# Attention in three windows: the middle window's scores masked from the largest by VectorE, both heads at once

## The diff under test

The scores of the middle window are no longer made by TensorE. It makes the largest window's alone, for both heads of a unit in one bank where they fit in 512 columns, and otherwise one head a bank: 96 chunks an image. ScalarE and VectorE split these into halves. VectorE then multiplies the halves of both heads by a mask, in fp16 and in one instruction a unit, one unit late, to get the middle window's. GpSimd masks the smallest window's from the largest's, both heads at once. There are five slots for units instead of four, the middle window's products with v come one place later and the smallest's three places earlier, and a third of the loads that stack k for the scores go away.

```diff
@@ -48,7 +48,7 @@
+PSUM_MASKED, MASKED = 0, (1, 2)
 FORBID = -57344.0
...
@@ -1521,7 +1522,7 @@
-        RING, SLOTS = 5, 4
+        RING, SLOTS = 5, 5
...
@@ -1540,23 +1541,19 @@
         def width(w, u):
             return widths[w][u]
 
-        def at_slot(w, u):
-
-            return (0, width(0, u), 2 * HALF)[w]
-
-        def pieces(n, m):
-
-            return [(0, n + m)] if n + m <= 512 else [(0, n), (n, n + m)]
-
-        in_unit = [pieces(width(0, u), width(1, u)) for u in range(NU)]
-        first_chunk = [2 * sum(map(len, in_unit[:u])) for u in range(NU + 1)]
+
+        AT = (0, HALF, 2 * HALF)
+        tall = {w: sum(window_reach(S // WINDOWS[w])) + RB for w in MASKED}
+        mask_at = {1: 0, 2: tall[1] * S}
 
         def chunks(u):
 
-            return in_unit[u]
-
-        def chunk_at(u, e=0, i=0):
-            return first_chunk[u] + (e and e * len(in_unit[u])) + i
+            return [(0, 2)] if 2 * width(0, u) <= 512 else [(0, 1), (1, 2)]
+
+        first_chunk = [sum(len(chunks(x)) for x in range(u)) for u in range(NU + 1)]
+
+        def chunk_at(u, i=0):
+            return first_chunk[u] + i
 
         NCH = chunk_at(NU)
...
@@ -1590,7 +1587,7 @@
 
         def lag(w):
 
-            return 2 * RING - 1 if w == MASKED else RING - 1
+            return RING - 1 + w
...
@@ -1616,6 +1613,16 @@
 
         def zero(b):
             return isinstance(b, int) and b == 0
+
+        def slot(b, u):
+            return (NU * b + u) % SLOTS
+
+        def masked(w, u):
+
+            p, h, t = units[u]
+            lo, _ = rows(w, h, t)
+            at = mask_at[w] + (lo - (RB * t - window_reach(S // WINDOWS[w])[1])) * S
+            return width(w, u), at, (lo - rows(0, h, t)[0]) * S, AT[w]
...
+        mask = sb("mask", [BP, (tall[1] + tall[2]) * S], F16)
         raw = sb("raw", [128, 2, NW, HALF])
         num = sb("num", [128, 2, NW, HALF])
         recb = sb("recb", [128, 2, NW, HALF])
...
@@ -1780,20 +1791,16 @@
             pool.partition_all_reduce(most[:], maxes[:], 128, ABSMAX).then_inc(k.s_wmax, 1)
             pool.wait_ge(k.s_const, since(80))
 
-            def smallest(b, u, e):
-
-                p, h, t = units[u]
-                m = width(MASKED, u)
+            def smallest(b, u):
+
+                m, at, of, to = masked(2, u)
                 if not m:
                     return
-                lo, _ = rows(MASKED, h, t)
-                of = at_slot(1, u) + (lo - rows(1, h, t)[0]) * S
-                at, into = (lo - (RB * t - low2)) * S, at_slot(MASKED, u)
-                pool.wait_ge(k.s_lo, since(NCH * b + chunk_at(u, e + 1)))
+                pool.wait_ge(k.s_lo, since(NCH * b + chunk_at(u + 1)))
                 if not zero(b) or u >= SLOTS:
-                    pool.wait_ge(k.s_av2, since(freed(b, MASKED, u)))
-                pool.tensor_tensor(sm[:, u % SLOTS, e, :, into:into + m], sm[:, u % SLOTS, e, :, of:of + m],
-                                   mask[:, at:at + m].unsqueeze(1).broadcast_to([BP, 2, m]), ALU.mult
+                    pool.wait_ge(k.s_av2, since(freed(b, 2, u)))
+                pool.tensor_tensor(sm[:, slot(b, u), :, to:to + m], sm[:, slot(b, u), :, of:of + m],
+                                   mask[:, at:at + m].unsqueeze(1).broadcast_to([BP, 4, m]), ALU.mult
                                    ).then_inc(k.s_smp, 1)
...
@@ -1901,13 +1907,25 @@
                     dve.scalar_tensor_tensor(v[:, :, e, 1, 0:HD], vf[:, :, e * HD:(e + 1) * HD], V_UP,
                                              v[:, :, e, 0, 0:HD], ALU.mult, ALU.subtract).then_inc(k.s_vlo, 1)
 
-            def low(b, u, e):
-                for i, (a, z) in enumerate(chunks(u)):
-                    n = chunk_at(u, e, i)
+            def low(b, u):
+                for i, (e, f) in enumerate(chunks(u)):
+                    n, m = chunk_at(u, i), width(0, u)
                     dve.wait_ge(k.s_hi, since(NCH * b + n + 1))
-                    dve.scalar_tensor_tensor(sm[:, u % SLOTS, e, 1, a:z], ring[0:BP, place(n) % RING, 0:z - a],
-                                             0.0, sm[:, u % SLOTS, e, 0, a:z], ALU.max, ALU.subtract
+                    dve.scalar_tensor_tensor(sm[:, slot(b, u), 2 + e:2 + f, 0:m], of_heads(place(n) % RING, f - e, m),
+                                             0.0, sm[:, slot(b, u), e:f, 0:m], ALU.max, ALU.subtract
                                              ).then_inc(k.s_lo, 1)
+
+            def middle(b, u):
+
+                m, at, of, to = masked(1, u)
+                if not m:
+                    return
+                dve.wait_ge(k.s_lo, since(NCH * b + chunk_at(u + 1)))
+                if not zero(b) or u >= SLOTS:
+                    dve.wait_ge(k.s_av1, since(freed(b, 1, u)))
+                dve.tensor_tensor(sm[:, slot(b, u), :, to:to + m], sm[:, slot(b, u), :, of:of + m],
+                                  mask[:, at:at + m].unsqueeze(1).broadcast_to([BP, 4, m]), ALU.mult
+                                  ).then_inc(k.s_mid, 1)
...
@@ -1933,8 +1951,9 @@
                 for u in range(NU):
                     if u in Y_AT and not first:
                         y_sum(b - 1, Y_AT.index(u), place_of(u) % RING)
-                    for e in range(2):
-                        low(b, u, e)
+                    low(b, u)
+                    if u:
+                        middle(b, u - 1)
...
@@ -2048,15 +2067,15 @@
                         if g >= 0 or not first:
                             sums(b, g, w)
 
-            def high(b, u, e, first):
-                if not e and (not zero(b) or u >= SLOTS):
+            def high(b, u, first):
+                if not zero(b) or u >= SLOTS:
                     act.wait_ge(k.s_av0, since(freed(b, 0, u)))
-                    act.wait_ge(k.s_av1, since(freed(b, 1, u)))
-                    act.wait_ge(k.s_smp, since(2 * freed(b, MASKED, u)))
-                for i, (a, z) in enumerate(chunks(u)):
-                    n = chunk_at(u, e, i)
+                    act.wait_ge(k.s_mid, since(freed(b, 1, u)))
+                    act.wait_ge(k.s_smp, since(freed(b, 2, u)))
+                for i, (e, f) in enumerate(chunks(u)):
+                    n, m = chunk_at(u, i), width(0, u)
                     act.wait_ge(k.s_s, since(NCH * b + n + 1))
-                    act.activation(sm[:, u % SLOTS, e, 0, a:z], ring[0:BP, place(n) % RING, 0:z - a], ACT.Relu
+                    act.activation(sm[:, slot(b, u), e:f, 0:m], of_heads(place(n) % RING, f - e, m), ACT.Relu
                                    ).then_inc(k.s_hi, 1)
                     sums_at(b, place(n), first)
...
@@ -2152,33 +2170,26 @@
                 elif other_in[was] in V_AT and not last:
                     pe.wait_ge(k.s_vf, since(NB * (b + 1) + V_AT.index(other_in[was]) + 1))
 
-            def score(b, u, e, i):
+            def score(b, u, i):
 
 
                 p, h, t = units[u]
-                head, (a, z) = 2 * p + e, chunks(u)[i]
-                bank = ring[0:BP, place(chunk_at(u, e, i)) % RING]
-                first = True
-                for w in PSUM_MASKED:
-                    at, row = at_slot(w, u), rows(w, h, t)[0]
-                    lo, hi = max(a, at), min(z, at + width(w, u))
-                    if lo < hi:
-                        of = row * S + lo - at
-                        for c, d in SIDES:
-                            mm = pe.matmul(bank[c:d, lo - a:hi - a], stacks[:, 0, head, t * BP + c:t * BP + d],
-                                           stacks[:, 1 + w, head, of:of + hi - lo], start=first, stop=True,
-                                           skip_group_check=True)
-                        first = False
-                for w in PSUM_MASKED:
-                    at, row = at_slot(w, u), rows(w, h, t)[0]
-                    up, down = window_reach(S // WINDOWS[w])
+                row, m = rows(0, h, t)[0], width(0, u)
+                up, down = window_reach(S // WINDOWS[PSUM_MASKED])
+                bank, (e0, e1) = ring[0:BP, place(chunk_at(u, i)) % RING], chunks(u)[i]
+                for e in range(e0, e1):
+                    for c, d in SIDES:
+                        mm = pe.matmul(bank[c:d, (e - e0) * m:(e - e0 + 1) * m],
+                                       stacks[:, 0, 2 * p + e, t * BP + c:t * BP + d],
+                                       stacks[:, 1, 2 * p + e, row * S:row * S + m], start=e == e0, stop=True,
+                                       skip_group_check=True)
+                for e in range(e0, e1):
                     for side, edge in ((0, RB * t - down), (1, RB * t + up + 1)):
-                        lo = max(a, at, at + (edge - row) * S)
-                        hi = min(z, at + width(w, u), at + (edge + RB - 1 - row) * S)
+                        lo, hi = max(0, (edge - row) * S), min(m, (edge + RB - 1 - row) * S)
                         if lo < hi:
-                            of = lo - at + (row - edge) * S
```

(63 more changed lines are left out.)

## What the kernel has to compute

```python
WINDOWS = (1, 2, 4)
...
q = jax.nn.sigmoid(q)
k = jax.nn.sigmoid(k)
v = v / jnp.maximum(jnp.linalg.norm(v, axis=1, keepdims=True), 1e-12)
Ik = _integral(k)
Ikv = _integral(jnp.einsum('bfhw,bghw->bfghw', k, v))
outs = []
for w in WINDOWS:
    ws = Hh // w
    wk = _box(Ik, ws, Hh, Ww)
    wkv = _box(Ikv, ws, Hh, Ww)
    attn = jnp.einsum('bdhw,bdfhw->bfhw', q, wkv)
    norm = jnp.einsum('bdhw,bdhw->bhw', q, wk)
    attn = attn / (norm[:, None] + 1e-06)
    outs.append(attn.reshape(b, C, Hh, Ww))
o = jnp.concatenate(outs, axis=1)
return jnp.einsum('bchw,oc->bohw', o, Wout) + bout[None, :, None, None]
```

## Baseline

| what | value |
|---|---|
| time before, median of 3 | 4974.15 us (4971.47 to 4975.98) |
| the profiled execution | 4964.13 us, span 4962.2 us |
| busy over the span | PE 89%, DVE 53%, ACT 45%, POOL 13% |
| scores in the trace (tile a_sm) | VectorE's from 3754.3 to 4919.0 us, GpSimd's from 3755.4 to 4918.3 us |
| granted TensorE clock, whole span | 0.951 |

### Profiler output for the unedited kernel

The page is one execution under the profiler, slowest core; times in us unless marked ns, Lnnn a source line. Parts: engine busy times, 40 slices in busy tenths (PEclk is TensorE's granted clock), DMA queues, the critical chain, the costliest instruction groups (busy, mean ns, idle before and its releaser), DMA issues. The chain is left out here.

```text
span 4962.2 us, 107246 instructions
## 1 busy us (share of the span) xinstructions
PE 4418.2 (89%) x45688; PEld 3376.6 (68%) x45688; DVE 2652.1 (53%) x4275; ACT 2238.8 (45%) x4153; POOL 637.2 (13%) x756
## 2 busy tenths in 40 slices
PE   4499999999999957799999999999977888888876
PEld 2298988988989824566666766667655665656655
DVE  5644444444444166535444354443537777877775
ACT  4634334334334156424333343333327666666664
POOL 0000000000000000000000000000004545454554
PEclk9799999999999978899999999999988999999998
DMA  4322222222222053312213121131213333323331
GB/s 168 85 64 75 81 66 75 75 73 75 68 74 78 22 191 106 96 45 87 62 55 101 45 87 62 55 98 48 87 38 87 89 85 93 86 67 89 91 88 50
DMA packets 166259, 392.92 MB, mean 79 GB/s; under 512 B 39334, under 2 KB 108438, under 8 KB 161612
## 3 DMA queue, kind: packets, MB, share of 16 engines
q1 hardware_dynamic: 165804, 386.44, 26.5%
HBM read 300.32 MB, written 66.18 MB: 74 GB/s over the span
## 5 line engine op out<-in xcount | busy, mean ns | idle before, releaser
L140 PE MATMUL m_ps_y<-weights,m_hh 128*112 128x512 f16 (+1 forms) x6720 | 1355.5, 358 | 21.6 <-DVE m_hh L1404 21.6
L140 PE MATMUL l_ps_h<-l_xo,weights 128*128 128x224 f16 (+1 forms) x13824 | 1196.6, 246 | 0.6 <-ACT l_h L964 0.6
L140 PEld LDWEIGHTS l_ps_h<-l_xo,weights 128*128 128x128 f16 x13824 | 1162.9, 96 | 34.5 <-issue 0.9
L140 PEld LDWEIGHTS m_ps_y<-weights,m_hh 128*112 128x112 f16 x6720 | 838.6, 130 | 454.1 <-DVE m_hh L1404 24.7
L1908 DVE SCALAR_TENSOR_TENSOR a_sm<-a_ring,a_sm 112x392 f16<-112x392 f32 (+11 forms) x1408 | 618.9, 490 | 198.2 <-ACT a_sm L2059 193.6
L2059 ACT ACTIVATE a_sm<-a_ring 112x392 f16<-112x392 f32 (+11 forms) x1408 | 546.8, 453 | 239.9 <-PE a_ring L2181 135.6
L1795 POOL TENSOR_TENSOR a_sm<-a_sm,a_mask 112x392 f16<-112x392 f16 (+4 forms) x640 | 517.0, 819 | 574.0 <-DVE a_sm L1908 559.7
L1427 DVE TENSOR_TENSOR m_y<-m_ps_y,m_y 112x512 f16<-112x512 f32 x280 | 177.6, 637 | 712.2 <-ACT m_y L1381 712.2
L2203 PE MATMUL a_acc<-a_sm,a_v 112*64 112x392 f16 (+7 forms) x6720 | 516.1, 285 | 37.3 <-ACT a_raw L2042 11.5
L1381 ACT ACTIVATE m_y<-m_ps_y 112x512 f16<-112x512 f32 x280 | 154.3, 551 | 825.2 <-PE m_ps_y L140 825.2
L2168 PE MATMUL a_ring<-a_stacks 128*64 128x392 f16 (+18 forms) x3200 | 401.5, 308 | 107.3 <-DVE a_sm L1908 84.9
(11 more groups left out here) (175 smaller groups left out, 4111.7 us busy)
## 6 DMA issues: line engine op xcount, KB each, us to landing
l_cm<-pos_d SPq DMA_DIRECT2D x56, 882.0 KB, 6.3
m_cm<-pos_d SPq DMA_DIRECT2D x56, 882.0 KB, 6.3
a_stacks<-q_d SPq DMA_DIRECT2D x288, 98.0 KB, 2.3
h_d<-l_h SPq DMA_DIRECT2D x56, 448.0 KB, 3.2
o_h<-h_d SPq DMA_DIRECT2D x56, 448.0 KB, 3.3
m_h<-h_d SPq DMA_DIRECT2D x56, 448.0 KB, 4.0
l_row<-pos_d SPq DMA_DIRECT2D x56, 441.0 KB, 7.8
m_row<-pos_d SPq DMA_DIRECT2D x56, 441.0 KB, 6.8
```

The source lines that it names most:

```text
L140: mm = pe.matmul(out, lhs(a), rhs(b), start=start and i == 0, stop=stop and i == 2, skip_group_check=True)
```

## Expected

VectorE was to become the attention stage's bound: 118 us an image, busy 86% of the time, makes an image of 137 us, 9 to 11 less, about 80 for the stage. Predicted 4890 us, range 4800 to 4985.

## Measured

Change in run time: +1.3%.

| | us | ratio to before, 95% interval |
|---|---|---|
| before | 4973.41 (4 runs) | |
| changed | 5039.1 (5032.11 to 5042.55, 4 runs) | 1.013, 1.0112 to 1.0148 |

The changed kernel is 66 us slower. The profiled execution has a span of 5038.6 us against 4962.2, and up to 3700 us the two are alike: VectorE is busy 1719.9 and 1720.3 us there. An image of the attention, from its first read-out to the next image's (images 2 to 7, worked out from the trace), takes 161.2 us where it took 151.5.

What follows compares the result with a forecast made beforehand.

Steps and rivals of the forecast that it cites:

- VectorE's subtraction: Attention scores on VectorE: with fewer score columns, the subtraction falls from 87 to 51 us an image.
- The new products: Attention on VectorE: 44 added mask products an image, between 24 and 54 us plus GpSimd slowing, taken as 44 us.
- The estimate of 30 us: The added VectorE products at the Trainium skill's two results a cycle for 16-bit tensor_tensor: 30 us an image, uncontended.
- VectorE 118 us an image: Attention stage: VectorE's remaining work plus 44 us of added products comes to 118 us an image.
- VectorE becomes the bound: Attention stage: VectorE, busy 86% of the time, limits an image to 137 us, 9 to 11 less.
- TensorE: Attention stage: 20 us of main products and 12 us of row-mask products go, leaving about 88 us an image.
- The rival that fell: Attention, raised in the experiments: middle-window products with v follow their mask too soon, TensorE waiting some 300 us; no chance given.
- The strongest way to be slower: Attention: products at the mixed rate collide with GpSimd, VectorE needs 145 us, an image 155; 5045 us; slower 0.21.

## Afterwards

### Why the prediction was wrong

**Main cause.** The forecast was 84 us faster; the kernel is 66 us slower, because VectorE and GpSimd stand still for each other when both read from SBUF, and the change set more of this going than it saved. When GpSimd was kept as busy on the scores (673 us against 629) but wrote a constant and read nothing, the changed kernel took 4942 us instead of 5039, and VectorE's busy time in the attention fell from 1069 to 890 us. These 97 us are more than the loss. With one short fill instead it took 4855; the kernel before with the same fill took 4923, so with GpSimd's reads out of both, and its work shortened in both, the change is worth 68 us. That a VectorE operation waits for GpSimd is read directly: of the 110 new products that found a GpSimd product running, 106 took longer by what was left of it, less 0.14 us.

**The terms that held.** VectorE's subtraction, which makes the low half of the scores, was to fall to 51 us an image and fell to 50.6 (768 at 527 ns over 8 images). The new products, the masks of the middle window, for which no row of before had a price, were put at 44 us an image, standing included, and took 41 (327.8 us over 8); undisturbed they cost 0.157 us plus 0.52 ns a column, 30.4 us an image. The Trainium skill (VectorE: DVE Perf Modes, the walkthrough of the modes) gives a 16-bit tensor_tensor two results a cycle. The estimate of 30 us made from it agrees.

**The step that failed** is the sum "VectorE 118 us an image". It saw that GpSimd slows operations with SBUF inputs, and charged this to the 44 new products of an image alone, leaving everything else that VectorE does at its old price. But GpSimd's products, issued for both heads at once, were up to 2.98 us long instead of 1.52, and other operations that came across one stood behind it: the squares of v went from 527 to 1226 ns, a 56 column scaling from 182 to 2034. VectorE stood 250 us in the attention where it had stood 80 (time of its operations beyond their undisturbed length); 84 of the 250 fell on the new products and 166 on the rest. In the sum of the forecast VectorE's 932 us behind 3700 us become 996 (8 images, 36 less and 44 more each); they became 1069.

**A second step failed with it:** that VectorE becomes the bound and is then busy 86% of the time. It was busy 80% of the attention, 75% with the short fill and 72% with the fill three times over, so it waited on others throughout. It idled 269 us behind 3700 us, where the forecast left about 180 (1262 us of span, less 84, less 996). In the profiled executions the forecast missed by 160 us, 73 of them in VectorE's busy time and 87 in its idle time.

**A part of that idle time is GpSimd's side,** which the forecast did not price anew. The masks start as GpSimd does, when a unit's subtractions end, and lengthen its products too: 492 us at the shortest of each shape, 629 measured, 517 before. Products that began in the course of a mask hold 130 of the 140 us of lengthening. So scores and normalised outputs came later to TensorE and ScalarE; with the fill three times as long, and VectorE standing little in both cases, the kernel took 88 us more.

**TensorE** was to come down by 32 us an image and came down by about 10 (1005 to 922 us over the attention). The score products did fall, from 401.5 to 263.7 us, but the products with v rose from 516 to 593 us, at a granted clock of 0.86 instead of 0.91 in the same stretch. About half of that rise is not the clock's: with the short fill, at 0.94, they took 556 us. TensorE was busy 71% of the stretch, less than before, which does not look like a bound; what the lower clock cost by itself was not tried.

**The rival that fell.** The engines idled 303 us until a mask ended, nearly all of it TensorE's, which looks like products with v issued too soon. Issued two places later, that wait fell to 95 us, the wait for subtractions rose by 118, and the time stayed at 5042 us.

**The strongest way to be slower** was named with 5045 us, by masks at the mixed rate colliding with GpSimd. The collision was right, the rate was not, and it had too small a chance. That its time came out is in part luck: VectorE needed 134 us an image (1069 over 8), not 145, and was busy 80% of the time, not the 94% that 145 of 155 us mean.

**What stays open.** By interpolation between the two fill kernels (223 us of fills at 4855, 673 at 4942), products of 492 us that disturb nobody would give an estimated 4907 us; no run has such products. The long fill was three short instructions, not one as long as a product, so what an instruction's length adds to its reads is not told apart. In the kernel before VectorE stood 80 us as well, and that kernel was run with the short fill alone; what it would win by fills as long as its products is not known.

### What to carry to other kernels

Before moving work to VectorE that reads two operands from SBUF, look at what GpSimd reads at that time, and price the collision for all that VectorE does from SBUF, and for GpSimd too, not for the new operation alone. A row that takes twice its column rate can be a sign that the two already meet: the one that did here before the change took 590 ns on average with no GpSimd product running at its start and 1797 with one. Merging GpSimd instructions makes the longest stand longer: splitting them once a head gave 30 of the 66 us back.

### What the runs showed of the hardware

A mask of VectorE's that is under way is not slowed when GpSimd starts (0.02 us over 134 masks); one that finds GpSimd at a product waits (0.74 us over 110 masks), and so do small operations (up to 2.1 us more for one of 0.19). Not every operation does: the subtraction from PSUM kept its time (0.56 us at 392 columns), and the fp16 scaling with one input, right behind a mask in whose course the product had begun, took 248 ns on average (28 times), 254 with none near. A fill, which reads nothing, leaves the operations with two SBUF inputs measured here nearly alone (squares 411 ns; 0.04 us over the 199 masks that found one of the triple fills running) but not all others: the fp16 scaling took 418 ns on average in the kernel with the short fill, at most 2.25 us, and 251 in the changed kernel; why was not tried. TensorE's granted clock over the same 300 us was 0.91 before, with TensorE busy 82%, 0.86 in the changed kernel at 71%, and 0.94 with the short fill at 78%.
